# A one-layer language tower on one core: the experts' first layer in 192-column halves, its bias after the turn, GELU on turned outputs

## The diff under test

The first layer's bias product is gone. The hidden 384 columns are split into two halves of 192, one in bank 0, one in bank 1 of PSUM (bank 1 is also where the turned result goes). For each half, the 192 inputs are 128 rows plus 64 rows; the two 64-row parts of an expert stand in the upper and the lower half of one weight tile, and are issued one after the other on the two row halves of the array. ScalarE copies the sums out with no GELU, TensorE turns them, VectorE adds the bias (now per partition and expert) as it takes the turned result out, and ScalarE applies GELU in place in SBUF.

```diff
+            def hidden(g):
+                r = g % RING
                 if g >= 1:
-                    pe.wait_ge(m["hid_gelu"], g)
+                    pe.wait_ge(m["hid_copied"], g)
+                    pe.wait_ge(m["hT_ready"], g)
...
-                pe.wait_ge(m["pick_ready"], g + 1)
-                mm(bank(0)[:, 0:HID], pick[:, g % PB, :], bhl[:, 0:HID], start=True, stop=False, skip_group_check=True)
...
-                for half in range(2):
+                for j in range(GE):
+                    for side in range(2):
+                        rows = slice(side * DB, (side + 1) * DB)
+                        mm(hid_half(side)[32 * j:32 * j + 32, :], slots(j, side, rows),
+                           w1r[r][rows, 3 * j + 2, :], start=True, stop=False,
+                           tile_position=(side * DB, 32 * j), skip_group_check=True)
+                for side in range(2):
                     for j in range(GE):
-                        last = mm(bank(0)[32 * j:32 * j + 32, 0:HID],
-                                  xsT[:, half, place_of(g, j), :, :].rearrange("d b s -> d (b s)"),
-                                  w1r[r][:, 3 * (j // 2) + j % 2 + half, :], start=False, stop=(half == 1),
+                        last = mm(hid_half(side)[32 * j:32 * j + 32, :], slots(j, 1 - side, slice(0, P)),
+                                  w1r[r][:, 3 * j + side, :], start=False, stop=True,
                                   tile_position=(0, 32 * j), skip_group_check=True)
                 last.then_inc(m["hid_filled"], 1)
...
             def expert_out(g):
                 r = g % RING
                 pe.wait_ge(w2_loaded[r], loaded(g))
-                pe.wait_ge(m["hT_ready"], g + 1)
+                pe.wait_ge(m["hT_gelu"], g + 1)
...
-            def gelus(g):
+            def h_copy(g):
                 act.wait_ge(m["hid_filled"], g + 1)
...
-                sc.activation(hs[:, g % 2, :], bank(0)[:, 0:HID], ACT.Gelu).then_inc(m["hid_gelu"], 1)
+                both = bass.AP(ps[:].tensor, ps[:].offset, ap=[list(ps[:].ap[0]), [512, 2], [1, W1H]])
+                sc.copy(hs[:, g % 2, :].rearrange("p (h c) -> p h c", h=2), both).then_inc(m["hid_copied"], 1)
+
+            def gelus(g):
+                act.wait_ge(m["hT_ready"], g + 1)
+                h = hT[:, g % 2].rearrange("p c r -> p (c r)")
+                sc.activation(h, h, ACT.Gelu).then_inc(m["hT_gelu"], 1)
...
             for s in range(NG + LAG + 1):
+                if s < NG:
+                    gelus(s)
                 if LAG - 2 <= s < NG + LAG - 2:
                     c_turn(s - LAG + 2)
                 if s + 1 < NG:
-                    gelus(s + 1)
+                    h_copy(s + 1)
...
-                v.tensor_copy(hT[:, g % 2].rearrange("p c r -> p (c r)"), bank(1)[:, 0:HC * P]).then_inc(m["hT_ready"], 1)
+                v.tensor_tensor(hT[:, g % 2].rearrange("p c (e r) -> p c e r", e=GE),
+                                bank(1)[:, 0:HC * P].rearrange("p (c e r) -> p c e r", c=HC, e=GE),
+                                bc(b1T[:, g].unsqueeze(3), [P, HC, GE, NB * NP]), ALU.add).then_inc(m["hT_ready"], 1)
```

More of the change, by code:

```diff
@@ L52, in build @@
     NP = a["p_phi"].shape[2] // NE
-    NG, _, W1C, HID = a["p_w1"].shape
+    NG, _, W1C, W1H = a["p_w1"].shape
+    HID = 2 * W1H
     NB, S, _ = out.shape
@@ L95, in build @@
         halves = sb("halves", [P, NB])
-        bhl = sb("bhl", [P, HID + D], F32R)
+        b2hl = sb("b2hl", [P, D], F32R)
+        b1T = sb("b1T", [P, NG, HC, GE])
         st6 = sb("st6", [P, NT, 6])
@@ L215, in build @@
         RING = 4
-        W1N, W2C = W1C * HID, GE * HC * D
+        W1N, W2C = W1C * W1H, GE * HC * D
         XN = 1 + P + 2 * DB
@@ L235, in build @@
         self_ = sb("self_", [P, NE + NB], where=biases)
-        bdup = sb("bdup", [P, HID + D], where=biases)
+        bdup = sb("bdup", [P, D], where=biases)
         gm = sb("gm", [P, NT], where=biases)
@@ L244, in build @@
         tables.close()
-        sb("beyond", [P, W1N + W2C - NE - NB - HID - D - 2 * NT - 4 * NP - 4 * KV], where=biases)
+        sb("beyond", [P, W1N + W2C - NE - NB - D - 2 * NT - 4 * NP - 4 * KV], where=biases)
         kv = [sb(f"kv{part}", [rows, KV], F32R, biases) for part, rows in (("Ah", P), ("Al", P), ("B1", P), ("B2", DB + 2))]
@@ L284, in bank @@
             return ps[:, k:k + n, :].rearrange("p k c -> p (k c)")
-        names = """in_ids in_tok in_wp in_attn in_mix in_phi v_chain a_chain p_chain x1l_zeroed
+        names = """in_b1 in_ids in_tok in_wp in_attn in_mix in_phi v_chain a_chain p_chain x1l_zeroed
               ones_ready half_ready mask_ready cnt_filled cnt_ready front_stats front_rstd xh_ready xT_filled xh_copied xl_ready
@@ L296, in build @@
             l_copied lmax_ready c_exp top_ready ctop_ready bias_ready pick_ready d_shifted d_shifted_v d_exp dispatched pair_done xs_stats
-            xs_rstd top_turned col_max ctop_filled xs_norm xsT_filled xsT_ready hid_filled hid_gelu hT_filled hT_ready y_filled
+            xs_rstd top_turned col_max ctop_filled xs_norm xsT_filled xsT_ready hid_filled hid_copied hT_filled hT_ready hT_gelu y_filled
             y_ready cT_filled cT_copied ct_lo y_split v_added yp_filled yp_taken ri_ready c_normed_a c_normed_v stored""".split()
@@ L407, in full_turned, with hid_half @@
             return xs[:, w % 2 * half:(w % 2 + 1) * half, :].rearrange("p a (c q) -> p (a c) q", q=P)
+        def hid_half(side):
+            return bank(side)[:, 0:W1H]
         def place_of(g, j):
@@ L495, in _ @@
             sp.dma_start(self_[:], a["c_sel"]).then_inc(m["in_phi"], 16)
-            sp.dma_start(bdup[:], a["p_bias"]).then_inc(m["in_phi"], 16)
+            sp.dma_start(bdup[:], a["p_b2"]).then_inc(m["in_phi"], 16)
+            sp.dma_start(b1T[:], a["p_b1"]).then_inc(m["in_b1"], 16)
             def load_w1(g):
@@ L1199, in _, with slots @@
                     xs_T(1, j - 2)
-            def hidden_bias(g):
+            def hidden(g):
+                r = g % RING
                 if g >= 1:
-                    pe.wait_ge(m["hid_gelu"], g)
+                    pe.wait_ge(m["hid_copied"], g)
+                    pe.wait_ge(m["hT_ready"], g)
                 else:
                     pe.wait_ge(m["xs_norm"], PAIRS + 1)
-                pe.wait_ge(m["pick_ready"], g + 1)
-                mm(bank(0)[:, 0:HID], pick[:, g % PB, :], bhl[:, 0:HID], start=True, stop=False, skip_group_check=True)
-            def hidden(g):
-                r = g % RING
                 pe.wait_ge(w1_loaded[r], loaded(g))
                 pe.wait_ge(m["xsT_ready"], PAIRS + g * PAIRS // NG + 1)
-                for half in range(2):
+                def slots(j, half, rows):
+                    return xsT[rows, half, place_of(g, j), :, :].rearrange("d b s -> d (b s)")
+                for j in range(GE):
[5 more added lines that the diff above has]
+                for side in range(2):
                     for j in range(GE):
-                        last = mm(bank(0)[32 * j:32 * j + 32, 0:HID],
-                                  xsT[:, half, place_of(g, j), :, :].rearrange("d b s -> d (b s)"),
-                                  w1r[r][:, 3 * (j // 2) + j % 2 + half, :], start=False, stop=(half == 1),
+                        last = mm(hid_half(side)[32 * j:32 * j + 32, :], slots(j, 1 - side, slice(0, P)),
+                                  w1r[r][:, 3 * j + side, :], start=False, stop=True,
                                   tile_position=(0, 32 * j), skip_group_check=True)
@@ L1221, in hidden_T @@
             def hidden_T(g):
-                pe.wait_ge(m["hid_gelu"], g + 1)
+                pe.wait_ge(m["hid_copied"], g + 1)
                 if g >= 1:
@@ L1231, in out_bias @@
             def out_bias(g):
+                pe.wait_ge(m["pick_ready"], g + 1)
                 if g >= 1:
@@ L1235, in out_bias @@
                     pe.wait_ge(m["xs_norm"], PAIRS + 3)
-                mm(bank(2)[:, 0:D], pick[:, g % PB, :], bhl[:, HID:HID + D], start=True, stop=False, skip_group_check=True)
+                mm(bank(2)[:, 0:D], pick[:, g % PB, :], b2hl[:], start=True, stop=False, skip_group_check=True)
             def expert_out(g):
@@ L1289, in _ @@
             pe.wait_ge(m["bias_ready"], 1)
-            hidden_bias(0)
             hidden(0)
@@ L1303, in _ @@
                     combine(q)
-                if s + 1 < NG:
-                    hidden_bias(s + 1)
                 if 0 < s < NG:
@@ L1652, in y_even @@
                 last.then_inc(m["y_ready"], 1)
-            gelus(0)
+            h_copy(0)
             for j in range(2, PAIRS):
@@ L1950, in beside @@
                     v.tensor_copy(halves[:], self_[:, NE:NE + NB])
-                    link(v.tensor_copy(bhl[:], bdup[:]))
-                    v.tensor_tensor(bhl[NE:P, :], bdup[NE:P, :], f(bhl[NE:P, :]), ALU.subtract).then_inc(m["bias_ready"], 1)
+                    link(v.tensor_copy(b2hl[:], bdup[:]))
```

(17 more changed lines are left out.)

## The computation

```python
hdn = _layernorm(Xs, ln_g[:, None, :], ln_b[:, None, :])
hdn = jnp.einsum('bnpd,ndh->bnph', hdn, w1) + b1[:, None, :]
hdn = jax.nn.gelu(hdn, approximate=False)
Ys = jnp.einsum('bnph,nhd->bnpd', hdn, w2) + b2[:, None, :]
Ys = Ys.reshape(bsz, n * p, d)
Y = jnp.einsum('bsd,bms->bmd', Ys, C)
```

## Baseline

| | before |
|---|---|
| median of 3 runs | 425.62 us |
| the profiled execution | 425.77 us, span 423.9 us |
| PE busy | 412.5 us (97%) |
| DVE, ACT, POOL busy | 312.5, 250.1, 160.1 us |
| chain that ended last | PE 88%, DVE 4%, POOL 3%, ACT 2%, issue 2% |
| granted TensorE clock | 0.999 of full |
| L1215, first layer's products, x256 | 24.0 us busy |
| L1285 and L1282, combining products | PE, 96 each |

### One profiled run, no edit

How to read it: one execution, slowest core, us unless ns; L and a number is a source line. 1 busy time by engine, 2 the same in 40 slices (tenths; PEclk the granted TensorE clock), 3 DMA queues, 4 the chain that set the end, 5 groups by cost and what they waited for, 6 DMA issues and landing times.

```text
span 423.9 us, 8502 instructions
## 1 busy us (share of the span) xinstructions
PE 412.5 (97%) x3106; PEld 343.3 (81%) x3106; DVE 312.5 (74%) x844; ACT 250.1 (59%) x454; POOL 160.1 (38%) x233
## 2 busy tenths in 40 slices
PE   8899999999999999999999999999999999999996
PEld 5577767797799898888889788899975778778796
DVE  6799973885799798878988987768877555445464
ACT  4687744798555557744335657988958544453320
POOL 5886110675310951300003780015033855545200
PEclk9999999999999999999999999999999999999999
DMA  3226300301000000000000050005839999994005
GB/s 105 62 65 205 108 2 0 113 2 31 2 1 2 0 2 0 3 0 2 0 2 2 2 223 2 1 2 205 353 131 377 426 419 422 421 420 179 2 2 148
DMA packets 9880, 47.07 MB, mean 111 GB/s; under 512 B 1584, under 2 KB 4272, under 8 KB 5616
## 3 DMA queue, kind: packets, MB, share of 16 engines
q1 hardware_dynamic: 7584, 43.21, 26.0%
q0 software_dynamic: 864, 2.36, 1.8%
q10 hardware_dynamic: 1392, 0.96, 0.7%
HBM read 44.96 MB, written 1.57 MB: 110 GB/s over the span
## 4 chain that ended last, share of the span: by engine, by line
PE 88%; DVE 4%; POOL 3%; ACT 2%; issue 2%; DMA 0%; POOLq 0%; ACTq 0%; DVEq 0%
PE ps L1111 10%; PE ps L1215 5%; PE ps L1041 5%; PE ps L1282 5%; PE ps L1244 4%; PE ps L1261 3%; PE ps L1020 3%; PE ps L1045 3%; PE ps L1276 3%; PE ps L1285 2%; PE ps L809 2%; PE ps L710 2%; PE ps L1091 2%; PE ps L1093 2%; PE ps L1092 2%; PE ps L1094 2%
## 5 line engine op out<-in xcount | busy, mean ns | idle before, releaser
L2159 DVE TENSOR_TENSOR res<-ps,res 128x192 f32<-128x192 f32 x112 | 35.5, 353 | 32.5 <-PE ps L1285 26.6
L581 POOL TENSOR_SCALAR ve<-mv 128x1 f32<-128x1 f32 x32 | 10.7, 335 | 83.7 <-DVE mv L1987 53.4
L1515 ACT CAST et<-ps 128x512 fp32r<-128x512 f32 x32 | 17.2, 591 | 35.0 <-PE ps L1020 35.0
L1507 ACT ACTIVATE zz<-zz,nmx 128x1024 f32<-128x1024 f32 x16 | 18.4, 1153 | 19.5 <-DVE nmx L1963 19.4
L1638 ACT CAST ech<-ps 128x1024 fp32r<-128x1024 f32 x12 | 12.2, 1013 | 29.6 <-PE ps L1261 29.6
L1282 PE MATMUL ps<-yh,ech 128*128 128x384 f32 x96 | 28.2, 374 | 0.0
L641 POOL TENSOR_TENSOR xve<-xve,mhalf 128x2 f32<-128x2 f32 x8 | 7.4, 922 | 52.6 <-DVE xve L2077 52.6
L2002 DVE CUSTOM_DVE_ANT_0 ec<-ps,zero 128x1024 f32<-128x1024 f32 x16 | 19.5, 1221 | 9.2 <-PE ps L1095 9.2
L1041 PE MATMUL ps<-V,et 128*128 128x384 f32 x128 | 25.3, 339 | 0.4 <-ACT et L1515 0.4
L1970 DVE TENSOR_TENSOR etl<-ps,et 128x512 fp32r<-128x512 f32 x32 | 20.6, 684 | 6.2 <-ACT et L1515 6.1
L1215 PE MATMUL ps<-w1r,xsT 128*32 128x384 f32 x256 | 24.0, 492 | 0.0
(11 more groups left out here) (328 smaller groups left out, 1308.3 us busy)
## 6 DMA issues: line engine op xcount, KB each, us to landing
w1r<-in_p_w SPq DMA_DIRECT2D x16, 1152.0 KB, 10.2
w2r<-in_p_w SPq DMA_DIRECT2D x16, 1152.0 KB, 8.8
phT<-in_p_phi SPq DMA_DIRECT2D x1, 1024.0 KB, 4.7
wT<-in_p_qkv SPq DMA_DIRECT2D x1, 774.0 KB, 4.2
out<-res SPq DMA_DIRECT2D x3, 192.0 KB, 2.9
out<-res ACTq DMA_DIRECT2D x3, 192.0 KB, 3.5
wpn<-in_p_wpn SPq DMA_DIRECT2D x1, 516.0 KB, 3.4
wpT<-in_p_wp SPq DMA_DIRECT2D x1, 512.0 KB, 3.9
```

Of the source, the lines that this page charges most:

```text
L1507: sc.activation(zz[:, i % 2, :], zz[:, i % 2, :], ACT.Exp, bias=nmx[:, i:i + 1], accum_out=rsum[:, i:i + 1]).then_inc(m["e_ready"], 1)
L2159: v.tensor_tensor(res[:, i, :], bank(5 + q % 3)[:, part * D:(part + 1) * D], res[:, i, :], ALU.add).then_inc(m["yp_taken" if part or tp == ...
```

## Timing with the edit

Change in run time: -0.23%.

The changed kernel takes 424.23 us (median of 20 executions, 423.99 to 425.70) against 425.66 us before (20 executions, 425.46 to 426.38). The ratio of the means is 0.9977 with a 95% interval of 0.9971 to 0.9984: faster by about 1.0 us, a small gain of 0.2% but clear of the noise (the medians lie 1.43 us apart). The 20 times lie in two clusters, 13 at 423.99 to 424.99 us with a mean granted TensorE clock of 0.999 or 1.0, and 7 at 425.44 to 425.70 us with 0.995 or 0.996; the profiled execution (425.51 us, 0.996) is one of the seven.

The account below looks back on a forecast made before the run. PE was taken to bound the expert loop from the fifth group on, hand-overs the earlier groups. 425.6 - 5.5 + 2.7 = 422.8 us, put at 423.3 because the 64-row products may overlap only in part; range 420.6 to 426.6 us.

Parts of the forecast that it names:

- TensorE sets the pace of the full groups, and what leaves it leaves the time: Expert loop: from the fifth group on PE works nearly without a gap, so work removed there shortens the time.
- the weights' transfers had slack: Expert loop: the transfers of the weights have slack; no cost was put on them.
- The bias product is worth 0.2 us a group: First layer on PE: its bias product starts 0.20 us before the next product; removing it saves about 0.2 us per group.
- The products in 192-column halves are worth 0.3 us a group, if the 64-row halves run at once: First layer on PE: 1.31 us becomes 1.0 us (2 x 0.17 for 64-row, 4 x 0.17 for the rest), 0.3 us less.
- the forecast 5.5 us: Full groups: bias and products together save 0.5 us a group, over some 10 or 11 groups 5.5 us.
- The 0.5 us that the forecast took off: First layer's 64-row products: they may overlap only in part, so 423.3 us was said instead of the sum of 422.8.
- The 0.17 us for four instructions: Second layer on PE: its 24 instructions of 192 columns end 1.16 us after their start, about 0.17 us a four.
- The first five groups lose 2.5 to 3 us to the hand-overs: Groups 0 to 4, where combining doesn't hide the waits for VectorE's step: 2.5 to 3 us lost.
- both waits: Early groups: ScalarE's GELU waits behind VectorE's step, and the next first layer waits for it through the shared PSUM bank.
- the 0.60 us that the second layer was said to wait already: Early groups before the change: the second layer already waits 0.60 us for VectorE's step, which starts at 326.76 us.
- forecast sum of 422.8: Whole kernel: 425.6 us less 5.5 for the full groups plus 2.7 for the early groups gives 422.8 us.

## Review

### Why the prediction was half right

Forecast: 423.3 us. The time came out within the forecast range at 424.23 us, but the gain is 1.0 us by the ratio of the means (1.4 us by the medians) where 2.3 us were forecast. **The main cause of the measured outcome:** a small steady gain on TensorE (0.34 us a full group, 3.4 us over ten groups) is mostly eaten by the first five groups, where VectorE's bias step has become the hand-over for both TensorE (it writes the PSUM bank that the step reads) and ScalarE (GELU), 2.4 us at the full clock; and in a third of the executions TensorE's new idle stretch also halves its clock for about 3.4 us, 1.4 us more. Two steps of the prediction failed: the gain of the 64-row products was priced at twice what it is, and the clock was left out.

- *TensorE sets the pace of the full groups, and what leaves it leaves the time.* Right: a full group went from 6.38 to 6.05 us, and by nearly the amount that left TensorE there. TensorE waits for nothing in the full groups, so the weights' transfers had slack, as forecast.
- *The bias product is worth 0.2 us a group.* Right: with the bias and GELU part of the change alone a full group took 6.20 us, 0.18 us less. The addition costs VectorE next to nothing (549 ns for its step, 545 before).
- *The products in 192-column halves are worth 0.3 us a group, if the 64-row halves run at once.* This step failed in its size: 0.15 us. The condition was met and still the gain was half. The 64-row part takes 0.48 us where 0.34 was reckoned; the 128-row part takes the 0.68 us forecast. With half the columns in the 64-row products it took 0.33 us: 0.15 us less for 96 columns, so all eight do stream together, and about 0.18 us are fixed, most of it (some 0.14 us by the starts in the two traces) between the last 64-row products and the first 128-row one. The loads show it: sixteen in 0.18 us, then 0.30 us without one. The sum priced streaming and no change of the tile's shape. Over ten groups that is 1.5 of the 2.1 us between the forecast 5.5 us and the measured 3.4 us; most of the rest is that ten groups count and not eleven. The 0.5 us that the forecast took off for halves that overlap only in part was taken off for a thing that didn't happen. The 0.17 us for four instructions was read as 1.16 us over six fours, which is 0.19; that the 128-row part takes just four times 0.17 rather follows from half of the 0.33 us for four of 384 columns. The Trainium skill, page TensorEngine Tiling (Array Packing), section Tiling Modes, lists 64x32 as eight independent tiles; the trace agrees, as eight run at once (the second eight start 0.19 us after the first eight).
- *The first five groups lose 2.5 to 3 us to the hand-overs.* Nearly right in size: in the traces at the full clock that keep one hand-over or both they took 24.3 to 24.7 us instead of 22.3, a loss of 2.0 to 2.4 us, and 21.5 us with both away. The forecast named both waits and counted them together, which was right by luck: they aren't parts of a sum. Each leads from the same VectorE step, so that with the bank wait away alone the kernel stayed at 424.2 us, with GELU left out alone it stood at 423.7 us (clock up), and with both away it took 421.7 us. One reading was off: the 0.60 us that the second layer was said to wait already is idle time of the weight loads; its products started 1.44 us after the first layer's (326.01 and 327.45 us) and not 1.31, so only 0.13 us late. A small gain at the start (group 0 turns 0.5 to 0.6 us sooner, with no bias product before it) was left out of the sum.
- *Nothing was said of the clock.* This was missed. Before the change TensorE was idle for 0.6 us ahead of group 0's turn and the clock stayed up; now 1.25 us more follow right behind that turn, and in 7 of 20 executions the mean clock is 0.995 or 0.996; the trace of one of them has it at 0.50 from 318 us to past 321 us. Those executions take 425.57 us in the median, the other 13 take 424.14. Over all executions that is 7/20 x 1.43 = 0.5 us on the mean. With ten useless transposes in the gap none of 5 executions dropped; with a bank of its own for the turned result, where the gap behind the turn is gone and one of 1.19 us comes 2.5 us of products later, none of 7. The Trainium skill, page TensorE: Matmul & The Clock Gate, section What's actually happening, names a clock gate with two levels, 1.2 and 2.4 GHz, set by how busy the engine has been recently; by that rule a new idle stretch is a risk, and the trace agrees with both levels (0.50 and 1.00 in its windows).

The sum from the profiles at the full clock: -0.6 (start) + 2.4 (groups 0 to 5, from the kernel with the gap filled) - 3.4 (ten full groups) = -1.6 us (-1.5 unrounded); the 13 executions with the clock up lie 425.66 - 424.14 = 1.5 us below the kernel before. From the forecast's own sum, a gain of 5.5 - 2.7 = 2.8 us, one comes to the measured 1.0 us by 2.1 us less in the full groups, 0.3 us less lost in the first ones, 0.5 us at the start, and 0.5 us lost to the clock. As an estimate, with the fixed gap of 0.18 us gone from ten groups the executions at the full clock would be near 422.3 us, close to the forecast sum of 422.8; with the error in the first groups and the start on the same side, that is in part luck. What stays open is why the 128-row loads don't run ahead: that they wait until the 64-row products are nearly through is read from the order of loads and products in two traces, and wasn't isolated further.

### What to carry to other kernels

Price a change of tile shape on TensorE as well as the columns: here 64-row products packed perfectly and still gave back half of their gain in a fixed 0.18 us, most of it before the next 128-row load. When one step of one engine gets two new waiters (a shared PSUM bank here, an operation at the head of another engine's queue there), the two waits cover each other, so removing one shows next to nothing (0 to 0.4 us here, and 2.4 us for both); test them together before clearing either. And look at what a new wait does to TensorE's idle time where another gap is close: here a wait that cost next to nothing by itself cost 1.4 us through the clock, in a third of the executions.

### What the runs showed of the hardware

- From the first product on 64x32 tiles to the first following one on 128x32 tiles, in float32, sixteen instructions took 0.33 us at 96 columns and 0.48 us at 192: about 0.18 us of it is fixed (an estimate from these two).
- Eight 64x32 float32 products at once, at about the pace of four 128x32 ones: the second eight started 0.19 us after the first at 192 columns, against 0.17 us from four to four, and 96 columns more for the sixteen cost 0.15 us.
- Idle stretches of 0.60 us and of 1.25 us, with one turn of 0.6 us between them, were followed by a granted clock of 0.50 for about 3.4 us in the traced execution, and by a mean clock of 0.995 or 0.996 in 7 of 20 executions of the same kernel (and in 5 of 10 without GELU); with the second stretch filled or gone from there, in none of 12. In the trace the turn of the slots' inputs in four pieces took 1.11 us instead of 0.66, and the 24 products of the second layer 1.88 us instead of 1.18.
- Gaps of 1.01, 1.19 and 1.43 us that followed on 2.5 us or more of products left the clock at 1.00.
